# Two batches of the shared expert moved into the tail of the cross attention, with an earlier routing choice and sixteen staging tiles

### Which function is being tuned?

```python
B, L, D = 4, 512, 128      # x; E = 8 experts, hidden 512, top 2
x = x + self_attention(layernorm(x))
x = x + cross_attention(layernorm(x), ctx_768)
y = layernorm(x).reshape(-1, D)
probs = sigmoid(y @ W_router)
topk_probs, topk_idx = top_k(probs, 2);  topk_probs /= sum + 1e-6
out = square(relu(y @ W_sh_up)) @ W_sh_down            # the shared expert
for e in range(E):
    out += combine[:, e:e + 1] * (square(relu(y @ W_up[e])) @ W_down[e])
x = x + out
```

### What does the change do?

Batches 0 and 1 of the shared expert move into steps NT+2 and NT+3 of the cross stage. Their matmuls use other PSUM banks, and the relu's buffer moves out of `qhi`, which the cross stage still uses, into `early`. The logits of the first half, their exponential and the choice come one step earlier, as do counts, places and shares. Behind the cross stage TensorE runs down(1), then the second half's transposes and logits, up(2), down(2), the counts, up(3), down(3). The residual adds of the shared expert are spread through VectorE's routing of the second half. The staging ring `ystage` grows from 8 to 16 tiles, with as many semaphores.

```diff
-        TRANSPOSE_BANK, LOGIT_BANK = (0, 0, 0, 1), (0, 2)
+        TRANSPOSE_BANK, LOGIT_BANK = (0, 0, 0, 5), (0, 6)
+        SHARED_UP_BANKS, SHARED_DOWN_BANK = (2, 3, 4), (1, 7)
...
-        YR = 8
+        YR = 16
...
-        ystage = sb_later("ystage", [P, YR, D])
+        ystage = early[:, 0:YR * D].rearrange("p (i d) -> p i d", i=YR)
...
-        shared_relu_buf = qhi[:, :, :].bitcast(F32)
+        shared_relu_buf = early[:, YR * D:YR * D + HC * L].rearrange("p (c n) -> p c n", c=HC)
...
@@ ScalarE @@
-                if t == NT + 2:
+                if t == NT + 1:
                     route_exp(0)
...
+                if t in (NT + 2, NT + 3):
+                    shared_relu(t - NT - 2)
+                    shared(t - NT - 2)
             root(5)
-            shared_relu(0)
             route_evacuate(2)
             route_evacuate(3)
             route_exp(1)
-            shared(0)
-            for b in range(1, B):
+            for b in range(2, B):
                 shared_relu(b)
                 shared(b)
@@ VectorE @@
-                if t == NT + 3:
-                    route_choice(0)
...
+                if t == NT + 2:
+                    route_choice(0)
+                if t == NT + 3:
+                    route_slots_first()
                 if t == NT + 4:
-                    route_slots_first()
-                if t == NT + 5:
                     route_shares(0)
             dve.wait_ge(s["cross_out_free"], NT)
             route_stats(1)
             route_norm(1)
+            shared_add(0)
             route_choice(1)
+            shared_add(1)
             route_slots_second()
             route_shares(1)
+            shared_add(2)
...
-            shared_add(0)
-            shared_add(1)
             for n in range(ST + 3):
...
                 if n == 1:
-                    shared_add(2)
                     shared_add(3)
@@ TensorE @@
             for t in range(NT + 7):
-                if t == NT + 4:
+                if t == NT + 3:
                     counts(0)
...
-                if t == NT + 2:
-                    route_logits(0)
...
+                if t == NT + 1:
+                    route_logits(0)
+                if t == NT + 2:
+                    pe.wait_ge(s["ffn_w_in"], 32)
+                    pe.wait_ge(s["cross_shifted"], NT)
+                    shared_up(0)
+                if t == NT + 3:
+                    shared_down(0)
+                    shared_up(1)
             pe.wait_ge(s["cross_out_free"], NT)
+            shared_down(1)
             pe.wait_ge(s["slots_ready"], 1)
...
-            shared_up(0)
             route_transposes(2)
             route_transposes(3)
             route_logits(1)
-            shared_up(1)
-            shared_down(0)
+            shared_up(2)
+            shared_down(2)
             counts(1)
-            for b in range(2, B):
-                shared_up(b)
-                shared_down(b - 1)
-            shared_down(B - 1)
+            shared_up(3)
+            shared_down(3)
```

More of the change, by code:

```diff
@@ L648, in route_evacuate, with shared, shared_relu @@
                 nc.scalar.activation(xnT[:, b * L:(b + 1) * L], ps[:, TRANSPOSE_BANK[b], :], ACT.Copy).then_inc(s["x3nT_free"], 1)
+            def shared(b):
+                for n in range(HC * b, HC * (b + 1)):
+                    act.wait_ge(s["shared_relu_ready"], n + 1)
+                    if b >= 2:
+                        act.wait_ge(s["shared_down_ready"], b - 1)
+                    nc.scalar.activation(shared_h[b % 2][:, n % HC, :], shared_relu_buf[:, n % 4, :], ACT.Square).then_inc(s["shared_hidden_ready"], 1)
+            def shared_relu(b):
+                for n in range(HC * b, HC * (b + 1)):
+                    act.wait_ge(s["shared_up_ready"], n + 1)
+                    if n >= HC:
+                        act.wait_ge(s["shared_hidden_ready"], n - HC + 1)
+                    nc.scalar.activation(shared_relu_buf[:, n % HC, :], ps[:, SHARED_UP_BANKS[n % 3], :], ACT.Relu
+                                         ).then_inc(s["shared_relu_ready"], 1)
             def route_exp(hf):
@@ L892, in _, with shared_add @@
             chain(nc.vector.tensor_scalar(xrow[:, :, D], tile_index[:, 0:NT], float(2 * P), below_sum[:, 0:1], ALU.mult, ALU.add))
+            def shared_add(b):
+                dve.wait_ge(s["shared_down_ready"], b + 1)
+                nc.vector.tensor_tensor(acc[:, b * TB:(b + 1) * TB, :], ps[:, SHARED_DOWN_BANK[b % 2], :].rearrange(
+                    "p (j n) -> p j n", j=TB), acc[:, b * TB:(b + 1) * TB, :], ALU.add).then_inc(s["shared_added"], 1)
             def route_stats(hf):
@@ L1340, in route_logits, with shared_up, shared_down @@
                 last.then_inc(s["logits_ready"], 1)
+            def shared_up(b):
+                for n in range(HC * b, HC * (b + 1)):
+                    if n >= 3:
+                        pe.wait_ge(s["shared_relu_ready"], n - 2)
+                    nc.tensor.matmul(ps[:, SHARED_UP_BANKS[n % 3], :], f_up[:, NE - 1, (n % HC) * P:(n % HC + 1) * P],
+                                     xnT[:, b * L:(b + 1) * L], start=True, stop=True).then_inc(s["shared_up_ready"], 1)
+            def shared_down(b):
+                pe.wait_ge(s["shared_hidden_ready"], HC * (b + 1))
+                if b >= 2:
+                    pe.wait_ge(s["shared_added"], b - 1)
+                for j in range(TB):
+                    for c in range(HC):
+                        last = nc.tensor.matmul(ps[:, SHARED_DOWN_BANK[b % 2], j * P:(j + 1) * P], shared_h[b % 2][:, c, j * P:(j + 1) * P],
+                                                f_dn[:, NE - 1, c, :], start=c == 0, stop=c == HC - 1)
+                last.then_inc(s["shared_down_ready"], 1)
             def counts(hf):
@@ L1409, in _ @@
                     last.then_inc(s["cross_out_full"], 1)
-            pe.wait_ge(s["ffn_w_in"], 32)
+                if t == NT + 1:
[7 more added lines that the diff above has]
+                    shared_up(1)
             pe.wait_ge(s["cross_out_free"], NT)
+            shared_down(1)
             pe.wait_ge(s["slots_ready"], 1)
[L1414 to L1429, removed]
-            shared_up(0)
             route_transposes(2)
@@ L1448, in _ @@
                     pe.wait_ge(s["slots_ready"], 2)
+                    pe.wait_ge(s["shared_added"], 3)
                 if n < ST:
```

### What did one profiled run look like?

One profiled execution on the slowest core, in us unless ns is written; L12 is line 12 of the kernel. 1 busy time (PEld: TensorE's weight loads), 2 busy tenths in 40 slices (PEclk: granted clock), 3 DMA queues, 4 the chain that ended last, 5 costly groups with the idle time before them and its releaser, 6 DMA issues.

```text
span 485.3 us, 10493 instructions
## 1 busy us (share of the span) xinstructions
PE 427.0 (88%) x3528; PEld 321.3 (66%) x3543; DVE 328.9 (68%) x933; ACT 222.0 (46%) x430; POOL 262.3 (54%) x382
## 2 busy tenths in 40 slices
PE   4867879998999989999999987998679999999960
PEld 4444546664766648666766675877546799999950
DVE  6754646776677766777684559998744657777764
ACT  1321635554455544555473626565336634434320
POOL 8700717776277754777475614553175675554440
PEclk9965979999999999999999999998879999999995
DMA  8432131322022220223201581000011122224206
GB/s 294 150 97 65 34 99 47 79 73 56 18 68 69 68 68 2 70 73 78 75 3 40 162 343 58 1 1 1 1 44 52 55 74 81 67 73 137 83 34 174
DMA packets 31234, 37.24 MB, mean 77 GB/s; under 512 B 5757, under 2 KB 22813, under 8 KB 30797
## 3 DMA queue, kind: packets, MB, share of 16 engines
q1 hardware_dynamic: 28764, 29.31, 21.5%
q0 software_dynamic: 2416, 7.25, 3.9%
HBM read 14.13 MB, written 9.56 MB: 49 GB/s over the span
## 4 chain that ended last, share of the span: by engine, by line
PE 70%; DVE 12%; SPq 6%; issue 4%; DMA 3%; ACT 3%; POOL 0%; DVEq 0%; POOLq 0%; ACTq 0%
PE ps L1275 10%; PE ps L1253 9%; PE ps L1290 7%; PE ps L1464 7%; PE ps L1474 6%; SPq L333 6%; PE ps L1230 3%; PE ps L1217 3%; PE ps L1427 3%; PE ps L1418 3%; PE ps L1225 2%; PE ps L1204 2%; DVE cstat L1030 2%; DVE cstat L1058 2%; PE ps L1179 1%
## 5 line engine op out<-in xcount | busy, mean ns | idle before, releaser
L622 ACT ACTIVATE probT<-ps 128x1024 f32<-128x1024 f32 (+3 forms) x128 | 88.3, 703 | 71.4 <-PE ps L1275 71.0
L498 POOL TENSOR_SCALAR_AFFINE_SELECT probT<-probT 128x256 f32<-128x256 f32 x128 | 52.0, 410 | 108.5 <-ACT probT L622 108.0
L789 DVE CUSTOM_DVE_ANT_0 ps<-ps,c_V 128x384 f32<-128x384 f32 (+1 forms) x128 | 78.0, 643 | 17.1 <-PE ps L1253 17.0
L1275 PE MATMUL ps<-big,lstack 98*128 98x512 f32 (+3 forms) x256 | 74.4, 381 | 7.3 <-ACT probT L622 3.7
L1253 PE MATMUL ps<-lstack,big 96*128 96x128 f32 (+3 forms) x256 | 74.7, 392 | 2.1 <-ACT wB L564 2.1
L1275 PEld LDWEIGHTS ps<-big,lstack 98*128 98x128 f32 x256 | 42.9, 195 | 35.6 <-issue 28.8
L492 POOL TENSOR_TENSOR early<-probT 128x768 f32<-128x768 f32 x32 | 58.4, 1824 | 0.0
L538 POOL DMA_INDIRECT y_tokens<-ystage,y_row x39 | 38.1, 977 | 34.5 <-DVE ystage L1114 33.2
L1253 PEld LDWEIGHTS ps<-lstack,big 96*128 96x128 f32 x256 | 49.0, 210 | 6.5 <-DVE negm L789 4.1
L792 DVE TENSOR_REDUCE negm<-ps 128x2 f32<-128x512 f32 (+1 forms) x48 | 31.8, 687 | 26.2 <-PE ps L1256 17.3
L1290 PE MATMUL ps<-probT,latent 128*32 128x128 f32 (+3 forms) x512 | 47.7, 447 | 0.0
(11 more groups left out here) (199 smaller groups left out, 780.7 us busy)
## 6 DMA issues: line engine op xcount, KB each, us to landing
big<-qhi SPq DMA_DIRECT2D x128, 64.0 KB, 2.0
big<-qlo SPq DMA_DIRECT2D x64, 64.0 KB, 2.0
x_slots<-probT POOLq DMA_DIRECT2D x1, 2515.5 KB, 8.6
xg<-x_slots SPq DMA_DIRECT2D x39, 64.5 KB, 1.9
f_up<-in_wup SPq DMA_DIRECT2D x1, 2304.0 KB, 9.0
f_dn<-in_wdown SPq DMA_DIRECT2D x1, 2304.0 KB, 14.0
probT<-y_tokens SPq DMA_DIRECT2D x4, 512.0 KB, 4.9
value_scratch<-c_V SPq DMA_DIRECT2D x8, 154.0 KB
```

Source lines behind the costliest of these rows:

```text
L498: nc.gpsimd.affine_select(out=probT[:, n % PIECES, :, 0:P], in_=probT[:, n % PIECES, :, 0:P], compare_op=ALU.is_ge, fill=0.0, base=0, patt ...
L622: nc.scalar.activation(probT[:, n % PIECES, :, 0:w], ps[:, 2 + 2 * (n % 2):4 + 2 * (n % 2), 0:w], ACT.Exp).then_inc(s["probs_ready"], 1)
L789: nc.vector.tensor_tensor_reduce(sc, sc, mask_add[:, L - w:L], -1.0, -2.0 * NEG, ALU.add, ALU.min, neg_max[:, u % 2, heads[0], j:j + 1]).t ...
L1275: last = nc.tensor.matmul(ps[:, bank, 0:w], lstack[:, b * L + i * P:b * L + (i + 1) * P], qstack[b % 2][:, h, i * P:L], start=True, stop=True)
```

### How long did it take before?

| what | value |
|---|---|
| time, median of 3 runs | 486.93 us (485.88 to 487.6) |
| the profiled execution | 487.08 us, its span 485.3 us |
| granted TensorE clock, mean | 0.945 |
| TensorE busy | 427.0 us (88%) |
| VectorE busy | 328.9 us (68%) |
| ScalarE busy | 222.0 us (46%) |
| GpSimd busy | 262.3 us (54%) |
| load of one slot tile, xg<-x_slots, issue to landing, median | 1.9 us |

### What was expected?

The prediction took a relay of TensorE, ScalarE and VectorE as the bound up to the slot loop, then TensorE alone. Tile 9's delay +2.0 and half clock +2.3 gave +4.3 us, hence 491.2 us, range 486.0 to 495.0.

### Faster or slower?

The edit cost 0.81% of the run time.

The changed kernel took 491.77 us (median of 20 runs, 487.48 to 498.75) against 486.64 us of the kernel before (20 runs beside it, 484.43 to 489.51). The ratio is 1.0081, 95% interval 1.005 to 1.0111: slower, by about 3.9 us on 486.64.

What follows compares the result with a forecast made beforehand.

Steps and rivals of the forecast that it cites:

- The cross stage's end: Last residual add of the cross stage: at about 360.4 instead of 355.91, +4.5 us, from chained durations.
- The counts, forecast 4.6 us later: Second half's counts behind up(2) and down(2): places start near 378.7 instead of 374.12, +4.6 us.
- the forecast chain at full speed: Predicted delay of the second half's places through the late counts, from earlier durations: +4.6 us.
- its new term: Ahead of the counts, down(2) must wait for relu and squares after up(2): 2.7 us the old order hid.
- The strongest way to the other side: Cross tail without two half-clock stretches: counts slip under 2 us, 3 us lead survives, 484.0 us; faster overall given 0.2.
- The 3 us lead: Shared work ends about 3 us earlier, slot loop starts near 388.5; the loop can't keep the lead.
- Tile 9's delay: Slot tile 9, first from the second scatter: 4.6 us late against 2.6 us slack, +2.0 us on loop and end.
- The clock's cost behind tile 9's wait: TensorE idle some 5 us ahead of slot 9, then a few microseconds at half speed: another 2 to 3 us.
- the sum of +4.3 us: Total predicted loss at the end: +2.0 us from tile 9's delay and +2.3 us from the half-speed clock.

### Why the prediction came out right, and where its steps missed

The forecast was slower, 491.2 us; measured were 491.77 us and a ratio of 1.0081 (interval 1.005 to 1.0111).

**The main cause held: the second half's counts come late, and slot tile 9 waits for its rows.** The counts say how many tokens chose each expert, and slot tile 9 is the first that needs the second half's scatter. In the changed kernel TensorE runs the counts behind up(2) and down(2) of the shared expert, the places, the scatter and the load of tile 9 follow in a chain, and TensorE waits 2.30 us for that load, which it never did before. Moving the counts of the changed kernel ahead of down(2), nothing else, brought the time to 487.98 us, ratio 0.9995 (0.9962 to 1.0029) to the kernel before. And in the kernel before, with no shared batch moved into the cross stage, counts delayed by 7.1 us gave 492.27 us, ratio 1.01 (1.0062 to 1.0139), with a wait of 3.47 us at tile 9.

**The cross stage's end, forecast 4.5 us later: held.** The relus and squares of batch 1 stand on ScalarE ahead of the last tile's evacuation. From the end of the first half's places the last residual add came after 9.2 us instead of 4.7. It did no harm by itself: with the counts moved ahead of down(2) the add is as late (9.2), and the loss is gone. (All distances below are counted from that same event, the end of the first half's places, since executions reach it at different times.)

**The counts, forecast 4.6 us later: the order was right, the size was too small for the profiled execution.** The places began 9.9 us later (32.8 us behind the end of the first half's places, against 22.9). The excess is clock: batch 1's downs took 5.21 us, batch 2's ups 5.25 and its downs 5.36 us on the chain of waits, where the kernel before had 3.57, 3.44 and 3.57, together 5.2 us. 9.9 less 5.2 is 4.7, which is the forecast chain at full speed; its new term, 2.7 us in which down(2) waits for relu and squares, measured 2.76. The strongest way to the other side had been that the counts slip by under 2 us, because the cross stage's tail runs without half-clock stretches. Its first part came true, the last ten matmuls of the cross stage took 1.38 us instead of 2.48, and the counts were late all the same.

**The 3 us lead at the slot loop's start: missed in the profiled execution.** The loop was to start at 388.5 and started at 396.29; counted from the end of the first half's places that is 4.1 us later than before (44.4 against 40.3). The forecast took the matmuls in front of it at full rate, and three groups of downs and one of ups ran more than half of their time at the lower clock (means of 0.67 to 0.71). With the counts ahead of down(2), where all three groups of downs took 3.84 us each, the loop started 1.3 us ahead of before, though batch 2's ups still took 5.38 us.

**Tile 9's delay, forecast +2.0 us from 4.6 us of delay less 2.6 us of slack: the subtraction held.** With the counts late in the kernel before, 7.1 us of delay became 3.7 us at tile 9; in the changed kernel 9.9 us became 6.5 us. So the term of 2.0 us was 6.5 in the profiled execution, because the delay that goes into it was larger. Both kernels leave 3.4 us: the slack of 2.65 us between the load's landing and its use before, and 0.7 us by which the stretch from the places' start to the load was shorter (26.7 and 26.6 us, against 27.4 before).

**The clock's cost behind tile 9's wait, forecast 2 to 3 us after an idle time of 5 us: the size was near, the place was wrong.** The wait was 2.30 us, because the loop started late too, and the granted clock behind it stayed at 1.00. The stretches with the 1.2 GHz level came earlier, within the groups from 361.5, 370.2, 378.2 and 391.0 us, ahead of which TensorE had idled for 1.75 and 0.45, for 0.74, for 2.76 and for 2.76 us. So the sum of +4.3 us came out near the measured one in part by luck, with two errors that offset: no loss behind the wait, and losses ahead of it that both delay the counts and use up the loop's lead. Where the clock did fall behind tile 9's wait, in two of the variants, the rest of the span took 1 to 2 us longer than in the other kernels (81.1 and 81.5 us against 79.2 to 80.0). The Trainium skill, "TensorE: Matmul & The Clock Gate", Part 1, says that the activity window runs free of the kernel, so the same kernel meets the gate differently from run to run. The runs agree in that much: the mean granted clock of the changed kernel's 20 runs went from 0.935 to 0.954, and the time with it: the six with 0.953 or more took 487.48 to 489.18 us, and the nine with 0.942 or less took 493.51 to 498.75.

**That the clock alone explains the loss fell.** With up(3) moved ahead of down(2), which closes the 2.76 us holes in which TensorE waited for the squares, and leaves the counts late, the kernel took 492.58 us, ratio 1.0063 (1.0021 to 1.0104). There the late counts showed in a second way: VectorE's add of batch 2 stands behind the places, and the second slot tile waited 6.47 us for it.

**What the moved batches are worth.** With the counts and up(3) both ahead of down(2) the kernel took 484.39 us (4 runs), ratio 0.9899 (0.9817 to 0.998), and tile 9 still waited 3.53 us in its profile. The idea of the change was sound and its order gave it back. The sixteen staging tiles ran only together with other parts; what they do alone was not tried. The forecast had them only keep VectorE from waiting for stores behind the later scatter. In the changed kernel's trace the first store goes out at 410.31 us; if it lands 2.3 us later, as the scatter ahead of it did, eight tiles would have held VectorE at slot tile 8 from 411.27 us for some 1.3 us (an estimate), while TensorE waited for tile 9's load until 413.32 in any case. The trace divides only the profiled execution into late counts and half clock. For the others the runs give this: at equal mean granted clock the changed kernel was still slower, 490.95 to 491.95 us at 0.947 to 0.950 (4 runs) against 485.16 to 488.45 of the kernel before (5 runs), and 487.48 to 489.18 at 0.953 or more (6 runs) against 484.67 to 485.27 at 0.952, the most it had (3 runs). So the loss isn't only a lower clock; how a typical run's 3.9 us divides exactly is open.

### What carries over to other kernels?

Work that fills an engine's holes is free only as long as the small results that others wait for don't end up behind it. Follow those results (here 44 tiny matmuls of counts) through every engine and DMA to the first use, and subtract the slack at that use: it was 2.65 us here, and the chain behind the counts was 27 us long. Where a group must wait for another engine's output, put an independent group between, and put the short, urgent one first; both moves cost one line each and turned a loss of 0.8% into a gain of about 1% (4 runs); the counts' move alone brought the time level with the kernel before.

### What did the runs show of the hardware that was not expected?

Idle times of nearly the same length didn't have the same effect on the clock. Behind a wait for tile 9 of 3.35 us the eight matmuls of an up took 1.92 us (granted clock 0.50), behind 3.53 us 1.88 us, but behind 3.47 us 1.07 us (granted clock 1.00). And batch 1's downs, the same instructions behind the same two idle times of 1.75 and 0.45 us, took 5.21 us in one kernel and 3.84 us in another. The first window (us, busy us and instructions of TensorE, its weight loads, VectorE, ScalarE and GpSimd, granted clock, DMA share, GB/s) is of the changed kernel with up(3) ahead of down(2), from tile 9 on; the second is of the kernel before with late counts, from tile 9 on:

```profile
411.20:414.60 3.40, 3.31 (x16) 3.32 (x17) 0.69 (x1) 0.79 (x2) 2.65 (x3) 0.50 0.36 103
```

```profile
414.10:416.00 1.90, 1.89 (x17) 1.89 (x18) 0.62 (x1) 0.80 (x2) 1.57 (x2) 1.00 0.49 137
```

What a hole does to the clock thus wasn't settled by its length in these executions; a forecast should carry it in the range rather than as a fixed term of the sum.
